# Moving an adaLN block's weight loads from SyncE's DMA queue to ScalarE's

## What was changed

SP keeps the loads of c, the tokens, the first part of the modulation weights, the identity and the value weights, the small loads of load_f, and all transfers of the recurrence. ScalarE issues the key weights (when the first row's tokens are there), the query weights (when the second row's are), the rest of the modulation weights, the gate weights and the output weights before its turns begin, each of the first two followed by one row's inverse root; and then the 7 largest loads of load_f (WQKV, ROT, WO, W1, W2), one at a step, in the stream of row 0's projections directly behind the gates. The order of load_f puts these 7 first. The query weights no longer wait for the value weights. All five strings of turns are different; no arithmetic is.

```diff
+N_BIG = 7
 SP_TURNS = (
-    "110010111122033021300100120101202010310313100222313002021321133301010011001101010011")
+    "11001000110022213301030211120320312120031003233012221133300110011001010110101")
...
 ACT_TURNS = (
-    "2222222233233232223333322000320320113321222131223333220333232100021213002222321233212133332203330302"
+    "2222233222222323232223322223333003021132021211022223322333322033323100032221020211322323212123332320"
...
         load_f = [
             *((WQKV[:, l, :], wqkv[l]) for l in range(DEPTH)),
             *((ROT[:, l, :, :, :], rot_d) for l in range(DEPTH)),
+            (WO[:, :, :, :], wo.rearrange("l (h p) d -> p l h d", p=P)), (W1[:, :, :], w1.rearrange("l d n -> d l n")),
+            (W2[:, :, :, :], w2),
             (scl[:, 0, :, :], qsc.partition_broadcast(P)), (scl[:, 1, :, :], ksc.partition_broadcast(P)),
-            (MASK[:, :, :], mask_d), (WO[:, :, :, :], wo.rearrange("l (h p) d -> p l h d", p=P)),
-            (LNG[:, :], lng), (LNB[:, :], lnb), (W1[:, :, :], w1.rearrange("l d n -> d l n")),
-            (B1[:, :, :, :], b1), (W2[:, :, :, :], w2), (B2[:, :], b2),
+            (MASK[:, :, :], mask_d), (LNG[:, :], lng), (LNB[:, :], lnb), (B1[:, :, :, :], b1), (B2[:, :], b2),
         ]
...
             sp.wait_ge(*s_x.of(0, 16))
             sp.dma_start(WV, wv).then_inc(s_load_v, 16)
-            sp.wait_ge(*s_x.of(1, 16))
-            sp.dma_start(WK, wk).then_inc(s_load_k, 16)
-            sp.wait_ge(s_load_v, 16)
-            sp.dma_start(WQ, wq).then_inc(s_load_q, 16)
-            sp.dma_start(wm[:, 2 * D:], wmod[:, 2 * D:]).then_inc(s_load_rest, 16)
-            for loads, done in ((load_gate, s_load_gate), (load_out, s_load_out)):
-                for dst, src in loads:
-                    sp.dma_start(dst, src).then_inc(done, 16)
...
-                for dst, src in load_f[k::2 * B]:
+                for dst, src in load_f[N_BIG + k::2 * B]:
                     yield
                     sp.dma_start(dst, src).then_inc(s_load_f, 16)
...
             act.wait_ge(s_c, 16)
             f(sil[:, :], cT[:, :], ACT.Exp, scale=-1.0).then_inc(s_setup_act, 1)
-            for b in range(B):
-                for _ in inverse_root(b, 0):
-                    pass
+            act.wait_ge(*s_x.of(0, 16))
+            nc.scalar.dma_start(WK, wk).then_inc(s_load_k, 16)
+            for _ in inverse_root(0, 0):
+                pass
+            act.wait_ge(*s_x.of(1, 16))
+            nc.scalar.dma_start(WQ, wq).then_inc(s_load_q, 16)
+            for _ in inverse_root(1, 0):
+                pass
+            nc.scalar.dma_start(wm[:, 2 * D:], wmod[:, 2 * D:]).then_inc(s_load_rest, 16)
+            for loads, done in ((load_gate, s_load_gate), (load_out, s_load_out)):
+                for dst, src in loads:
+                    nc.scalar.dma_start(dst, src).then_inc(done, 16)
+
+            def large():
+                for dst, src in load_f[:N_BIG]:
+                    yield
+                    nc.scalar.dma_start(dst, src).then_inc(s_load_f, 16)
...
                         yield from a_project(b, "k", g)
                         if b == 0:
                             yield from gates()
+                            yield from large()
                     yield from a_natural(b, n)
```

More of the change, by code:

```diff
@@ L202 @@
 SP_TURNS = (
-    "110010111122033021300100120101202010310313100222313002021321133301010011001101010011")
+    "11001000110022213301030211120320312120031003233012221133300110011001010110101")
 PE_TURNS = (
-    "0000000001111100111100101001011011001010000110101111010001001111011000010000010011101111010000100101"
-    "1101011010100010000010010011110001000101111110010001000110111100101101110100101100110010010101100100"
-    "1000011101101001000110110011011011000100110010101111010001011011111011011010010001010001011100110101"
@@ L208 @@
-    "0011001000100101001101010110110101110010101011001100111100010101100110111010101111010001000011110111"
-    "0111")
-DVE_TURNS = (
[L211 to L215, removed]
+    "0000000011111011110011010010100101101100110000010111010001001110111001000010000110110111000101001010"
@@ new lines @@
+    "1110101100010000100001010011110110101000111011001001101000011101001001000011100110110001101000101010"
+    "0101010101101101001001100110111101001000010110111101100100101101111110010011001010110001011011100101"
+    "0011001001000101010101001001101100110110110100110110100101101010101011101101011111010010000101111110"
+    "1101")
+DVE_TURNS = (
+    "2233222300320211231222333230023221201303003020111111223232033020302220013120003011331001112121200332"
+    "4401421420433224200300400311435515214235030330201211110150002552500000335202010100131003020201011100"
+    "0031201111010013102302110301111301031110121000301023001100113101100101001001100133110110110000010110"
+    "1110110110011112211112121201100020102330000330213000201210110301311001120310001013101310101201010310"
+    "01100011131001011010110111001100011001011100111101001111011101")
@@ L216 @@
 ACT_TURNS = (
-    "2222222233233232223333322000320320113321222131223333220333232100021213002222321233212133332203330302"
-    "0200331332210201222122112234424230322113033330030032235552231320113120213130020030332312302120011030"
-    "1121003132320201301012103021123303010110001011303301101111001110100221122201211022020330330321203022"
-    "13301301011031213302201310010131100033101010111011100100011111")
+    "2222233222222323232223322223333003021132021211022223322333322033323100032221020211322323212123332320"
@@ L221 @@
+    "3323300030021323201102222122311223444332210313330302330200322231552021501223100300203112330323220100"
+    "1031120302231110231030313012010122301133003100101100110310331110011110010122112220121102200233033301"
+    "023022130230103101213001122330310101130001310130101101111010100110111")
 POOL_TURNS = (
-    "3322223300221132663062602361326661632203023236210244102322323244031032552331323225050012323322230310"
-    "110123223323230011133333112222200002222200313333012121222333331101030232323322110103333311")
+    "2233223003211266633620620636163223160232630231202231044222322404222312203013055023322321235503333310"
@@ L226, in adaln_block @@
+    "011221223233330011133333112222200002222201333330101123222233303010121323333221210013333311")
 def adaln_block(nc, x, wq, wk, wv, wout, beta_rows, beta_cols, wqkv, qsc, ksc, wo, lng, lnb, w1, b1, w2, b2, c, wmod,
```

## What the kernel has to compute

```python
mod = (silu(c) @ wmod).reshape(16, 6, 1, -1)
sa, ca, ga, sb, cb, gb = (mod[:, i] for i in range(6))   # ga, gb: magnitude at least 0.25
h = layernorm(x) * (1 + ca) + sa
x = x + ga * attn(h, Wq, Wk, Wv, Wout, betas)
h = layernorm(x) * (1 + cb) + sb
x = x + gb * ffn(h, wqkv, q_scale, k_scale, wo, ln_g, ln_b, w1, b1, w2, b2)

# attn: 8 segments of 64 tokens, 16 heads of 64, one after the other
z = z + sk.sum(-2)                       # sk = elu(k) + 1, sq = elu(q) + 1
att_dot = softmax(q k^T / 8) v
att_mem = (sq @ mem) / (sq @ z)
mem = mem + sk^T v
y = (gate * att_mem + (1 - gate) * att_dot) @ Wout.T
# ffn: 2 layers, each: shift, qkv, l2norm, rotary, local attention (window 64), wo,
#      shift, layernorm, w1, gelu gate, w2
```

## Baseline

| what | value |
|---|---|
| time, median of 3 | 411.37 us (410.62 to 412.85) |
| profiled execution: its own time | 411.08 us |
| its span on the slowest core | 409.2 us |
| PE busy | 336.3 us (82%) |
| DVE busy | 263.4 us (64%) |
| ACT busy | 222.5 us (54%) |
| POOL busy | 159.3 us (39%) |
| DMA moved | 26.22 MB, mean 64 GB/s |

### Its profile

How to read it: one execution, slowest core, us unless ns; L and a number is a source line. 1 busy time by engine, 2 the same in 40 slices (tenths; PEclk the granted TensorE clock), 3 DMA queues, 4 the chain that set the end, 5 groups by cost and what they waited for, 6 DMA issues and landing times.

```text
span 409.2 us, 12827 instructions; the slowest of 8 cores (402.8 to 409.2 us)
## 1 busy us (share of the span) xinstructions
PE 336.3 (82%) x5256; PEld 234.0 (57%) x5256; DVE 263.4 (64%) x576; ACT 222.5 (54%) x465; POOL 159.3 (39%) x200
## 2 busy tenths in 40 slices
PE   2895997796699998878969888695998797796985
PEld 1585776575588866736546565442444555664443
DVE  3449468342844789797895764648487765746465
ACT  1384674583356685445576774433654775743240
POOL 0000331604544467777557823002458578220000
PEclk9998899898899999899999999899899998989899
DMA  5956356565124053110102010000102020100001
GB/s 143 218 169 168 94 152 162 144 204 150 33 61 136 8 162 85 28 28 2 33 22 54 4 41 0 15 0 0 28 0 54 2 54 0 41 15 2 0 0 51
DMA packets 33272, 26.22 MB, mean 64 GB/s; under 512 B 21184, under 2 KB 28736, under 8 KB 33088
## 3 DMA queue, kind: packets, MB, share of 16 engines
q1 hardware_dynamic: 33216, 25.42, 23.9%
HBM read 16.44 MB, written 5.24 MB: 53 GB/s over the span
## 4 chain that ended last, share of the span: by engine, by line
PE 50%; ACT 11%; DVE 11%; issue 10%; DMA 10%; SPq 4%; POOL 3%; DVEq 0%; POOLq 0%; ACTq 0%
ACT rowmem L1477 9%; PE banks L816 5%; PE banks L908 5%; PE banks L870 4%; PE banks L614 4%; PE banks L761 4%; PE banks L888 4%; PE banks L858 3%; DMA rowmem<-in_beta_rows 2%; PE banks L826 2%; PE banks L846 2%; PE banks L627 2%; DMA gz_d<-rowmem 2%; PE banks L751 2%; PE banks L918 2%
## 5 line engine op out<-in xcount | busy, mean ns | idle before, releaser
L1477 ACT ACTIVATE rowmem<-banks 128x512 f32<-128x512 f32 x194 | 117.8, 636 | 111.6 <-PE banks L816 37.9
L1477 ACT ACTIVATE rowmem<-banks,nb,rs 128x128 f32<-128x128 f32 x128 | 47.3, 481 | 11.1 <-DVE nb L1259 11.1
L816 PE MATMUL banks<-WQKV,rowmem 128*128 128x512 f32 x88 | 47.3, 632 | 4.8 <-ACT rowmem L1477 1.6
L1777 POOL TENSOR_TENSOR rowmem<-rowmem,ROT 128x1024 f32<-128x1024 f32 x16 | 37.7, 2356 | 7.6 <-DVE rowmem L1237 7.6
L1477 ACT ACTIVATE rowmem<-rowmem 128x512 f32<-128x512 f32 x61 | 37.0, 626 | 4.3 <-DVE rowmem L1111 2.1
L1726 POOL TENSOR_TENSOR rowmem<-rowmem,KEEP 128x512 f32<-128x512 f32 x16 | 21.1, 1331 | 43.7 <-DVE KEEP L1402 39.6
L614 PEld LDWEIGHTS banks<-rowmem,early 128*64 128x64 f32 x1024 | 33.4, 145 | 5.5 <-issue 5.1
L614 PE MATMUL banks<-rowmem,early 128*64 128x64 f32 x1024 | 36.1, 231 | 0.6 <-issue 0.6
L1746 POOL TENSOR_TENSOR rowmem<-rowmem 128x512 f32<-128x512 f32 x14 | 18.2, 1301 | 33.9 <-DVE rowmem L1136 33.8
L858 PE MATMUL banks<-ID,rowmem 128*128 128x128 f32 x128 | 21.9, 299 | 11.4 <-ACT rowmem L1477 11.3
L870 PEld LDWEIGHTS banks<-rowmem 128*64 128x64 f32 x512 | 19.3, 149 | 20.9 <-DVE rowmem L1265 8.7
(11 more groups left out here) (135 smaller groups left out, 646.2 us busy)
## 6 DMA issues: line engine op xcount, KB each, us to landing
v_d<-rowmem SPq DMA_DIRECT2D x8, 512.0 KB, 3.7
rowmem<-v_d SPq DMA_DIRECT2D x32, 128.0 KB, 3.4
rowmem<-rowmem SPq DMA_DIRECT2D x28, 130.0 KB, 2.3
rowmem<-gz_d SPq DMA_DIRECT2D x28, 128.0 KB, 3.3
WQKV<-in_wqkv SPq DMA_DIRECT2D x2, 768.0 KB, 5.5
early<-in_wout SPq DMA_DIRECT2D x2, 512.0 KB, 10.3
ROT<-in_rot_d SPq DMA_DIRECT2D x2, 512.0 KB, 6.9
W<-in_w SPq DMA_DIRECT2D x1, 682.0 KB, 7.1
```

Source lines behind the costliest of these rows:

```text
L816: mm(tile[:, :], RS[b][:, t * P:(t + 1) * P], WQKV[:, l, w * INNER:(w + 1) * INNER], start=True, stop=True).then_inc(f_ready[b], 1)
L1477: return nc.scalar.activation(o, i, func, **kw)
L1777: g_.tensor_tensor(kab[b], kh[b].unsqueeze(1).broadcast_to([P, 2, LH, DH]), ROT[:, l, 2:4, t, :].unsqueeze(2).broadcast_to([P, 2, LH, DH]) ...
```

## Measured

The kernel now needs 3.7% more time.

| | before | after |
|---|---|---|
| time, median of 4 | 412.11 us (410.62 to 415.71) | 426.73 us (425.13 to 429.14) |
| ratio | | 1.037, 95% interval 1.030 to 1.044 |
| cores' spans in the profiled execution | 402.8 to 409.2 us | 415.0 to 426.7 us |

The change makes the kernel 3.7% slower. The work is the same: 12,827 instructions, 26.22 MB of DMA. In some executions the cores of one die had a lower granted clock and took longer, so every time in this document is from executions without that, and a mean span is taken over the cores of those dies whose four cores all had a granted clock above 0.925.

A forecast was written before the change was run, and what follows sets the result against it. TensorE, busy 82% of the span, sets the pace, stopped in the first 100 us by the loads' order and SP's serial issue. Terms +1 +1.5 -6 = -3.5 us give 408.0 us, range 401.5 to 415.0.

The forecast's parts named there:

- the stages behind 100 us "little": Behind 100 us: no load stands in these stages' way, so the new order of turns shifts them little; no term in the sum.
- Seven large issues, about 4 us of ScalarE: At the start: seven large issues take about 4 us of ScalarE, with some 4 MB of traffic, during the values' round trip.
- +1.5 us for the loads' traffic beside the values' round trip: At the start: large issues and their traffic meet the values' round trip; with SP freed of one load, +1.5 us, an estimate.
- net +1 us: At the start: ScalarE's first copy about 3.3 us later, its 2.3 us idle for beta rows before GATE gone; about +1 us.
- About -6 us near 80 us: At the gathered sums: most of TensorE's 4.0 us wait for GpSimd's product and 2.7 us more should go; about -6 us.
- The strongest way to the other side: First 60 us: 4 MB burst slows round trips and ScalarE's copies 6 to 8 us, half of 6.7 returns; near 415 us.

## Afterwards

### Why the prediction was wrong

The prediction was 408.0 us, faster by 0.8%; the kernel took 426.7 us, slower by 3.7%. The main cause of the outcome is the new order of turns, which was dismissed: put in alone, with every load left on SP, it took 420.3 to 425.3 us, and the cores' mean span rose from 405.8 to 415.5 us, 9.7 of the 14.4 us that the whole change cost; with the loads on ScalarE the same new order cost 6.9 us. The second cause is one held DMA issue on ScalarE, 4.6 us.

1. **The new order of turns shifts the stages behind 100 us "little", a term of zero: wrong, and the largest miss.** With the new order used only for what runs behind 105 us, where no large load is issued, spans were 6.6 us longer; with it used only up to 105 us, 4.8 us. In the late stretch row 1 starts its last output product of the first half at 201.0 us instead of 191.7, and TensorE's lag, counted by matmuls begun, grows from 0.7 us at 119 us to 6.3 us at 210 us. Row 0 is 11 to 17 of TensorE's steps ahead of row 1 in its steps 180 to 260, where the old strings have 8 to 15. That the larger lead is what costs was argued from the strings and those times, not shown by a run of its own. The diff rewrote five strings, and the sum had no term for them but zero.

2. **"Seven large issues, about 4 us of ScalarE": the price of an issue was mis-sized.** Six of the seven took 4.9 us together on the slowest core. The other one, W1, took 6.70 us on the slowest core and 3.9 to 9.1 us over all eight; TensorE idled 7.76 us behind it. It is held because of packets that stand in the queue: with the WO load alone (1,024 packets of 512 bytes) moved out of the burst, the issue took 0.4 to 1.5 us, though 3.6 of the 4.1 MB stayed in the burst. That gave 4.6 us back under the new turns (mean spans 420.2 to 415.6) and 4.8 us under the old ones (413.3 to 408.5). The Trainium skill, in "Perfetto Trace Analysis", section "DMA Instruction — HWDGE (DVE, Sync)", has a descriptor buffer between the issue and the engines that move the data, and says that these may start before the issue is over "if more descriptors are generated than fit in the descriptor buffer". A long issue would then be one that meets a full buffer. The trace fits this and does not show the buffer itself: about 1,500 to 1,670 packets stood in ScalarE's queue at the held issue, and no more than about 1,000 where its issues were not held.

3. **+1.5 us for the loads' traffic beside the values' round trip, with SP freed of issuing the load that stood there: the sign was right, and the price too small.** A second queue does not free the values. With the large loads spread over ScalarE's work and none of its issues held, SP's six reads of the values took 11.62 us to issue, against 4.43 us from the same moment with no load beside them. With the old turns, the loads on ScalarE and WO out of the burst, TensorE was 1.6 us behind at 24 us and 7.6 us at 60 us. The Trainium skill, in "DMA: Bandwidth & Descriptors", section "Issuing engines are not separate DMA queues", says that DMAs of all issuing engines run on the same 16 DMA engines and interleave; this case agrees as far as those two numbers go. The same section calls the time to initiate a DMA usually small against the DMA itself; here W1's was 6.7 us of the 17.1 us to its landing.

4. **ScalarE's first copy 3.3 us later, its wait of 2.3 us for the beta rows gone, net +1 us: close.** The first copy came at 15.81 us instead of 13.52 (+2.3), and the gates' exponential (GATE), which had waited for the beta rows, at 21.45 instead of 20.95 (+0.5). The wait for the beta rows did vanish.

5. **About -6 us near 80 us, where SP had issued large loads just ahead of the gathered sums: right in mechanism and about in size.** With the old turns, the loads on ScalarE and WO out of the burst, TensorE does its matmuls in the order of before. There it was 7.3 us behind at 68 us, 2.8 us at 83 us and 0.4 us at 119 us: 6.9 us came back. In the changed kernel the lag fell from 13.6 to 6.7 us over the same part, and TensorE's wait for GpSimd's product with the sums fell from 4.0 to 0.4 us. But this only repays what the start lost.

6. **The strongest way to the other side had the burst of 4 MB as its mechanism, at 415 us.** With the old turns and the burst, the kernel took 419.1 us, mean span +7.5 us. A burst that costs the start more than the later stage gives back stood in the prediction, with too small a price; a held issue did not, nor the turns that come on top.

The parts: order of turns 9.7 us, held issue 4.6 us, together 14.3 of 14.4 us. This sum depends on the way that is taken: the queues' other effects were +2.7 us with the old turns and did not show on top of the new ones (415.5 and 415.6 us), and taken in the other order the parts are 2.7 us for these, 4.8 for the hold and 6.9 for the turns. The turns are the largest part either way.

Some of the 9.7 us may belong to SP's grouping of the loads, which differs from before's in all three kernels with new turns and loads on SP; that was not run by itself. It is no more than a part of it: with the old order up to 105 us in that grouping, the first output product was 2.1 us later than before (110.9 against 108.8), and the 6.9 us are from two kernels in which ScalarE issues all the large loads.

Last, the clock. TensorE was busy 343.9 us instead of 336.3 for the same 5,256 matmuls on the slowest core. Its granted clock from 32 to 60 us, a mix of the levels 1.2 and 2.4 GHz, was 0.74 against 0.88: a group of 96 matmuls took 4.58 us there, and 3.02 us at 29 us in before. That came after 7.76 us in which TensorE was idle, but the hold is not the only way to it: with the old turns, the loads on ScalarE and WO out of the burst, where nothing held ScalarE, it was 0.73 to 0.82 in that stretch on the eight cores, and before itself has 0.76 to 0.94. No run prices the clock by itself.

### What to carry to other kernels

When a diff moves DMAs and reorders the engines' programs together, price the order as a term of its own, and time each part alone: here the part that the change's title does not mention was the larger one. A load issued by ScalarE cost it 0.3 to 0.6 us here when the large loads were spread out; count packets and not only bytes, and keep a load with many short ones (1,024 of 512 bytes) out of a burst, or on an engine that computes nothing. A second queue saved issue time on SP, but it gave the small transfers no right of way.

### What the runs showed that I had not expected

- One DMA issue on ScalarE lasted 3.9 to 9.1 us, on all eight cores, with 1,500 to 1,670 packets in its queue.
- SP's issues are slowed too: six reads of the values (512 packets of 256 bytes each) took 4.2 to 5.3 us to issue with no loads beside them and 9.9 to 12.2 us with the large loads spread out in the other queue. The count of packets alone does not explain this: with about 1,050 standing in SP's queue, the third of these reads took 0.6 us to issue on one core and 5.0 us on another. Why is open.
- The hold cost the same under either order of turns (4.6 and 4.8 us), although the start that it delays is laid out differently in the two.
